# Position attention in a four-layer kernel: joined value and output weights, queries on partitions, coordinates by a split transpose

**Profile.** One profiled execution on the slowest core, in us unless ns is written; L12 is line 12 of the kernel. 1 busy time (PEld: TensorE's weight loads), 2 busy tenths in 40 slices (PEclk: granted clock), 3 DMA queues, 4 the chain that ended last, 5 costly groups with the idle time before them and its releaser, 6 DMA issues. The chain is left out here.

```text
span 6995.8 us, 71504 instructions
## 1 busy us (share of the span) xinstructions
PE 5760.9 (82%) x24900; PEld 2947.8 (42%) x24900; DVE 3808.3 (54%) x8244; ACT 2692.6 (38%) x3560; POOL 1034.3 (15%) x720
## 2 busy tenths in 40 slices
PE   5886887767788888888869896799789867798998
PEld 3544544224322222222224343465455544455567
DVE  5775776114588888888843232555355557322221
ACT  3443443114376766667653232323223324010100
POOL 2332332004301111011111111000000000212112
PEclk8887888988799999999989998899899989899999
DMA  0000001655633233232311211000000013223245
GB/s 23 13 20 14 13 20 38 216 187 191 165 39 47 35 44 42 34 50 36 39 47 48 73 48 65 6 13 19 13 10 15 13 53 108 81 75 91 78 115 137
DMA packets 369011, 415.28 MB, mean 59 GB/s; under 512 B 25696, under 2 KB 342880, under 8 KB 368480
## 3 DMA queue, kind: packets, MB, share of 16 engines
q1 hardware_dynamic: 360608, 392.58, 22.7%
q0 software_dynamic: 6144, 16.79, 0.8%
q10 hardware_dynamic: 1920, 1.57, 0.1%
HBM read 289.75 MB, written 119.54 MB: 59 GB/s over the span
## 5 line engine op out<-in xcount | busy, mean ns | idle before, releaser
L1331 DVE TENSOR_REDUCE c1b_mx<-c1b_psum 128x1 f32<-128x512 f32 x2048 | 1281.5, 682 | 177.3 <-PE c1b_psum L1204 165.2
L1297 ACT ACTIVATE c1b_pT<-c1b_psum 128x1024 f32<-128x1024 f32 x1024 | 1038.0, 1029 | 508.5 <-PE c1b_psum L1240 479.5
L1204 PE MATMUL c1b_psum<-c1b_ks,c1b_qs 48*128 48x512 bf16 x2048 | 598.5, 405 | 168.5 <-DVE c1b_mx L1331 146.7
L1254 PE MATMUL c1b_psum<-c1b_pT,c1b_v 128*32 128x512 f32 x4096 | 590.0, 646 | 0.0
L1240 PE MATMUL c1b_psum<-c1b_qs,c1b_ks 51*128 51x512 bf16 x2048 | 506.0, 397 | 57.6 <-DMA c1b_qs<-c1b_mT 54.0
L1204 PEld LDWEIGHTS c1b_psum<-c1b_ks,c1b_qs 48*128 48x128 bf16 x2048 | 140.4, 94 | 934.8 <-DVE c1b_mx L1331 745.7
L2486 PE MATMUL d_psum<-d_xT,d_w 128*128 128x512 f32 x1024 | 446.2, 596 | 1.8 <-DVE d_xT L2505 1.8
L622 POOL TENSOR_TENSOR a_gm<-a_gm,a_t 128x512 f32<-128x512 f32 x240 | 323.7, 1349 | 155.2 <-DVE a_t L610 128.5
L610 DVE SCALAR_TENSOR_TENSOR a_t<-a_ex,a_bdt,a_psum 128x128 f32<-128x128 f32 x1024 | 278.7, 342 | 91.0 <-PE a_psum L588 41.8
L2513 ACT ACTIVATE d_gate<-d_psum 128x512 f32<-128x512 f32 x128 | 76.4, 597 | 629.1 <-PE d_psum L2486 629.1
L2486 PEld LDWEIGHTS d_psum<-d_xT,d_w 128*128 128x128 f32 x1024 | 196.0, 192 | 242.8 <-issue 242.1
(11 more groups left out here) (396 smaller groups left out, 9691.5 us busy)
## 6 DMA issues: line engine op xcount, KB each, us to landing
b_w<-in_w SPq DMA_DIRECT2D x64, 1024.0 KB, 10.1
scratch_qk_parts<-c1a_parts SPq DMA_DIRECT2D x64, 384.0 KB, 2.6
c_x<-scratch_x SPq DMA_DIRECT2D x48, 512.0 KB, 3.9
d_w<-in_w SPq DMA_DIRECT2D x48, 512.0 KB, 6.0
c1b_qs<-scratch_qk_parts SPq DMA_DIRECT2D x180, 128.0 KB
c1b_ks<-scratch_qk_parts SPq DMA_DIRECT2D x180, 128.0 KB
c_w<-in_w SPq DMA_DIRECT2D x16, 1024.0 KB, 8.1
scratch_x<-c_x SPq DMA_DIRECT2D x32, 512.0 KB, 2.9
```

Source lines behind the costliest of these rows:

```text
L1204: last = nc.tensor.matmul(ps[:, bank, :], qs[rows, slot, head, m * P:(m + 1) * P], ks[rows, slot, head, :], start=True, stop=True)
L1254: last = nc.tensor.matmul(ps[32 * i:32 * i + 32, 7, :], v1[:, n % 2, m, head, :], pT[:, (4 * w + i) % RING, :], start=m == 0, stop=m == Q - 1,
L1297: prob_made(nc.scalar.activation(pT[:, t % RING:t % RING + 2, :], ps[:, bank:bank + 2, :], ACT.Exp, scale=HD ** -0.5))
L1331: tile_done(nc.vector.tensor_reduce(mx[:, g % 2, m, head % GH, half:half + 1], ps[:, bank, :], AX.X, ALU.max, negate=True))
```

**Timings so far.**

| what | us |
|---|---|
| median of 3 runs (6979.53 to 6992.18) | 6988.23 |
| profiled execution, its own time | 6997.35 |
| profiled execution, span | 6995.8 |
| TensorE matmul busy in the span | 5760.9 (82%) |
| VectorE busy | 3808.3 (54%) |
| ScalarE busy | 2692.6 (38%) |
| GpSimd busy | 1034.3 (15%) |
| expert products L1970, first and last start | 4419.4 to 5647.9 |
| squares L1817 by columns 512, 384, 256, 128: mean ns | 711, 604, 498, 391 |
| bf16 product of 512 columns L1973: mean ns | 381 |

**Task.**

```
v    = xn @ wv.T + bv                        # 512 x 256
pos  = xn @ w3d.T + b3d                      # 512 x 3, a point for each token
dist = pairwise L2 distance of pos           # 512 x 512
pr   = exp(-dist / 4), only keys at or before the query
attn = (pr @ v) / pr.sum(over keys)
so   = attn @ wo.T + bo
x    = x + so * silu(ffn(xn))                # ffn: 8 experts, top 2, and a shared one
```

**Patch.** Ahead of the loop, the value and output weights are multiplied to `wvo`, and the value bias with the output weights to `bvo`. The gate and coordinate weights share one tile `gp` and one product. The tokens' coordinates are split into three bf16 parts, transposed to 9 rows, and three products with a 0/1 matrix `axis` sum the parts and broadcast them into b0, b1 and b2, from where the squares read them directly. The value product (now with `wvo`) comes after the squares. In the mix the probabilities are the stationary operand and the values with a column of ones the moving one, so that queries lie on partitions and the sum is column 256; one instruction for each block of 128 queries divides and adds the output bias. The output product is gone.

```diff
--- before.py
+++ after.py
@@ -1669,10 +1669,13 @@
         ps = ph.psum()
         ident, ones, upto = c["ident"], c["ones"], c["upto"]
         wv, wo = ph.sb("wv", [P, KD, DM]), ph.sb("wo", [P, KD, DM])
-        bv, bo = ph.sb("bv", [P, DM]), ph.sb("bo", [P, DM])
-        w3, bias3 = ph.sb("w3", [P, KD, 3]), ph.sb("b3", [P, 3])
-        w3r = ph.sb("w3r", [P, KD, 3, P])
-        gw, gb = ph.sb("gw", [P, KD, E2]), ph.sb("gb", [P, E2])
+        bv, bo = ph.sb("bv", [P, KD]), ph.sb("bo", [P, DM])
+        bvr = ph.sb("bvr", [P, KD, P])
+
+        wvo, bvo = ph.sb("wvo", [P, KD, DM]), ph.sb("bvo", [P, DM])
+        gp, bias3 = ph.sb("gp", [P, KD, E2 + 3]), ph.sb("b3", [P, 3])
+        gb = ph.sb("gb", [P, E2])
+        axis = ph.sb("axis", [9, 3, P], BF16)
...
+            (bv[:, :], d["bv"]), (bo[:, :], d["bo"].partition_broadcast(P)),
+            (gp[:, :, E2:], rows("w3d")), (bias3[:, :], d["b3d"].partition_broadcast(P)),
+            (gp[:, :, 0:E2], rows("gate_w2")), (gb[:, :], d["gate_b2"].partition_broadcast(P)),
...
-            v = ph.sb(f"v_{i}", [P, Q, DM])
-            pb = ph.sb(f"pb_{i}", [P, 3, S])
-            npk = ph.sb(f"npk_{i}", [P, Q, 3])
+            v = ph.sb(f"v_{i}", [P, Q, DM + 1])
+            pos, npk = ph.sb(f"pos_{i}", [P, Q, 3]), ph.sb(f"npk_{i}", [P, Q, 3])
+            prem = ph.sb(f"prem_{i}", [P, Q, 3])
+            ppk = ph.sb(f"ppk_{i}", [P, Q, 3, 3], BF16)
+            ppT = ph.sb(f"ppT_{i}", [9, S], BF16)
             sq = ph.sb(f"sq_{i}", [P, 3, S])
             pr = ph.sb(f"pr_{i}", [P, Q, S])
-            rs = ph.sb(f"rs_{i}", [P, S])
-            oT = ph.sb(f"oT_{i}", [P, KD, S])
+            rs = ph.sb(f"rs_{i}", [P, Q])
...
-            g = v
+            g = v[:, :, 0:DM]
             (x_in, stored, sq_made, sq_read, up_made, relu_made, squared, weighted) = (ph.counter(f"{n}{j}") for n in (
                 "x_in", "stored", "sq_made", "sq_read", "up_made", "relu_made", "squared", "weighted"))
...
@@ -1745,66 +1750,63 @@
             yield
 
 
-            pbank = (b3, b0, b1)
+            pbank = (b0, b1, b2)
+
             @block.tensor
             def _(pe):
                 pe.wait_ge(*at["xnT"])
                 for q in range(Q):
                     for k in range(KD):
-                        nc.tensor.matmul(ps[:, b2, q * 8:q * 8 + 8], xnT[:, k, q * P:(q + 1) * P], gw[:, k, :],
-                                         start=k == 0, stop=k == KD - 1)
-                    for k in range(KD):
-                        last = nc.tensor.matmul(ps[:, b2, 64 + q * 4:64 + q * 4 + 3], xnT[:, k, q * P:(q + 1) * P], w3[:, k, :],
+                        last = nc.tensor.matmul(ps[:, b2, q * 16:q * 16 + E2 + 3], xnT[:, k, q * P:(q + 1) * P], gp[:, k, :],
                                                 start=k == 0, stop=k == KD - 1)
                 at["pk"] = T(last)
-                for r3 in range(3):
-                    if r3:
-                        pe.wait_ge(*free[pbank[r3]])
-                    for k in range(KD):
-                        last = nc.tensor.matmul(ps[:, pbank[r3], :], w3r[:, k, r3, :], xnT[:, k, :], start=k == 0, stop=k == KD - 1)
-                    T(last)
-                at["pb"] = T.n
 
             @block.vector
             def _(dve):
                 dve.wait_ge(T.sem, at["pk"])
-                V(nc.vector.tensor_copy(sc[:, :, :], ps[:, b2, 0:Q * 8].rearrange("p (q e) -> p q e", q=Q)))
+                logits = ps[:, b2, 0:Q * 16].rearrange("p (q e) -> p q e", q=Q)
+                link(dve, V, nc.vector.tensor_tensor(pos[:, :, :], logits[:, :, E2:E2 + 3],
+                                                     bias3[:, :].unsqueeze(1).broadcast_to([P, Q, 3]), ALU.add))
+                V(nc.vector.tensor_copy(sc[:, :, :], logits[:, :, 0:E2]))
                 at["sc_raw"] = V.n
-                link(dve, V, nc.vector.tensor_tensor(npk[:, :, :], ps[:, b2, 64:64 + Q * 4].rearrange("p (q e) -> p q e", q=Q)[:, :, 0:3],
-                                                     bias3[:, :].unsqueeze(1).broadcast_to([P, Q, 3]), ALU.add))
                 free[b2] = (V.sem, V.n)
-                V(nc.vector.tensor_scalar(npk[:, :, :], npk[:, :, :], -1.0, None, ALU.mult))
-                for r3 in range(3):
-                    dve.wait_ge(T.sem, at["pb"] - 2 + r3)
-                    V(nc.vector.tensor_scalar(pb[:, r3, :], ps[:, pbank[r3], :], bias3[:, r3:r3 + 1], None, ALU.add))
-                    free[pbank[r3]] = (V.sem, V.n)
-                at["pb_sb"] = V.n
-
-
-
-            @block.tensor
-            def _(pe):
-                for q in range(Q):
-                    if q % 2 == 0:
-                        pe.wait_ge(*free[b2 + q // 2])
-                    for k in range(KD):
-                        last = nc.tensor.matmul(ps[:, b2 + q // 2, q % 2 * DM:(q % 2 + 1) * DM], xnT[:, k, q * P:(q + 1) * P],
-                                                wv[:, k, :], start=k == 0, stop=k == KD - 1)
-                at["v"] = T(last)
+                link(dve, V, nc.vector.tensor_copy(ppk[:, :, 0, :], pos[:, :, :]))
+                link(dve, V, nc.vector.tensor_tensor(prem[:, :, :], pos[:, :, :], ppk[:, :, 0, :], ALU.subtract))
+                link(dve, V, nc.vector.tensor_copy(ppk[:, :, 1, :], prem[:, :, :]))
+                V(nc.vector.tensor_tensor(ppk[:, :, 2, :], prem[:, :, :], ppk[:, :, 1, :], ALU.subtract))
+                at["ppk"] = V.n
+                at["npk"] = V(nc.vector.tensor_scalar(npk[:, :, :], pos[:, :, :], -1.0, None, ALU.mult))
 
             @block.scalar
             def _(act):
                 act.wait_ge(V.sem, at["sc_raw"])
                 at["sig"] = A(nc.scalar.activation(sc[:, :, :], sc[:, :, :], ACT.Sigmoid))
 
-            @block.vector
-            def _(dve):
-                dve.wait_ge(T.sem, at["v"])
-                V(nc.vector.tensor_tensor(
-                    v[:, :, :], ps[:, b2:b2 + 2, :].rearrange("p a (q e) -> p (a q) e", q=2),
-                    bv[:, :].unsqueeze(1).broadcast_to([P, Q, DM]), ALU.add))
-                free[b2] = free[b3] = (V.sem, V.n)
-
+            @block.tensor
+            def _(pe):
+                pe.wait_ge(V.sem, at["ppk"])
+                if b3 in free:
+                    pe.wait_ge(*free[b3])
+                for q in range(Q):
+                    last = nc.tensor.transpose(ps[0:9, b3, :].bitcast(BF16)[:, q * P:(q + 1) * P],
+                                               ppk[:, q, :, :].rearrange("p a b -> p (a b)"), identb[:, :])
+                at["ppT"] = T(last)
+
+            @block.vector
+            def _(dve):
+                dve.wait_ge(T.sem, at["ppT"])
+                at["ppT_sb"] = V(nc.vector.tensor_copy(ppT[:, :], ps[0:9, b3, :].bitcast(BF16)[:, 0:S]))
+                free[b3] = (V.sem, V.n)
+
+            yield
+
+            @block.tensor
+            def _(pe):
+                pe.wait_ge(V.sem, at["ppT_sb"])
+                for r3 in range(3):
+                    pe.wait_ge(*free[pbank[r3]])
+                    last = nc.tensor.matmul(ps[:, pbank[r3], :], axis[:, r3, :], ppT[:, :], start=True, stop=True)
+                at["pb"] = T(last)
 
             for m in range(Q):
                 @block.scalar
@@ -1812,9 +1814,12 @@
                     if m:
                         act.wait_ge(sq_read.sem, m)
                     else:
-                        act.wait_ge(V.sem, at["pb_sb"])
+                        act.wait_ge(V.sem, at["npk"])
+                        act.wait_ge(T.sem, at["pb"])
                     for r3 in range(3):
-                        sq_made(nc.scalar.activation(sq[:, r3, m * P:], pb[:, r3, m * P:], ACT.Square, bias=npk[:, m, r3:r3 + 1]))
+                        sq_made(nc.scalar.activation(sq[:, r3, m * P:], ps[:, pbank[r3], m * P:], ACT.Square, bias=npk[:, m, r3:r3 + 1]))
+                    for bank in pbank:
+                        free[bank] = (sq_made.sem, 3 * m + 3)
 
                 @block.vector
                 def _(dve):
@@ -1826,6 +1831,24 @@
                     at["sq"] = V(nc.vector.tensor_scalar(pr[:, m, m * P:], pr[:, m, m * P:], TINY, None, ALU.max))
                 if m == 1:
                     yield
+
+            @block.tensor
+            def _(pe):
+                for q in range(Q):
+                    if q % 2 == 0:
+                        pe.wait_ge(*free[b0 + q // 2])
+                    for k in range(KD):
+                        last = nc.tensor.matmul(ps[:, b0 + q // 2, q % 2 * DM:(q % 2 + 1) * DM], xnT[:, k, q * P:(q + 1) * P],
+                                                wvo[:, k, :], start=k == 0, stop=k == KD - 1)
+                at["v"] = T(last)
+
+            @block.vector
+            def _(dve):
+                dve.wait_ge(T.sem, at["v"])
+                at["v_sb"] = V(nc.vector.tensor_tensor(
+                    v[:, :, 0:DM], ps[:, b0:b0 + 2, :].rearrange("p a (q e) -> p (a q) e", q=2),
```

(76 more changed lines are left out.)

**Predicted.** TensorE was taken to bound the position-attention stage. Per sequence, about 13.8 us removed and 4 us put back were said to leave 9.5 us, x 16 about 152 us, less about 8 us once: 6844 us, range 6790 to 6895.

**Effect.** Faster: a run takes 1.5% less time than it did.

The changed kernel takes 6875.97 us (median of 4 runs, 6869.83 to 6890.70) against 6987.32 us of the kernel before in 4 runs: a ratio of 0.9845, interval 0.9826 to 0.9863, 111 us less. That is clear of the spread of the runs, though under 2%. The forecast was 6844 us with a range of 6790 to 6895.

A forecast was written before the change was run, and what follows sets the result against it.

The forecast's parts named there:

- TensorE sets the pace; count its time first.: Position-attention stage, two sequences interleaved: TensorE bounds it, working 20.45 of 25 us at granted clock 0.93; the other two engines touched have slack.
- 13.8 us of TensorE time less a sequence.: TensorE work removed per sequence: gate and coordinates 1.75, broadcast 6.2, ones columns 2.3, output product 3.6 us.
- A stall of 6 us behind the squares, 2 us behind the scaled output, in all 4 us more waiting.: TensorE waits for all twelve squares, replacing roughly 4.5 us idle, and for banks after the mix; 4 us put back altogether.
- 9.5 us less for each of 16 sequences, 152 us.: Position-attention stage: net gain per sequence after removed TensorE work and added waits, multiplied over all 16 sequences.
- the shorter latency: Where a pass has one sequence in flight: dropping the wide reciprocal of 3.4 us shortens latency; no gain was sized.
- About 8 us for joining the weights.: Preamble: multiplying the weights together ahead of the loop costs about 8 us, once.
- The other side, 7050 us by a stall of 18 us: Squares' ScalarE/VectorE chain delays the other sequence's Relu; TensorE stalls 18 us a sequence at value product and mix; slower: 0.04.

**Why the prediction was right, and where a term was off.**

The main cause of the 111 us is that TensorE, which sets the pace of this stage, has less to do, above all at mix and output. With joined weights and new mix alone the kernel took 6889.41 us, 98 us less than the 6987.66 us of the kernel before. With as many products as the removed output product put back on TensorE, unread, the changed kernel went from 6875.97 to 6934.52 us. In its trace the time from one sequence's store to the next's, with two sequences interleaved (an interval below; 12 of them in the two passes), grew by the 3.5 us that these products take, with VectorE's work unchanged.

- **"TensorE sets the pace; count its time first."** Right, by the run just named.
- **"13.8 us of TensorE time less a sequence."** Too much: its busy time fell by 10.2 us (70.7 to 60.5). Two terms were mis-sized. The value product, counted as unchanged at 3.6 us, takes 6.5 us, as the clock falls to half during the wait ahead of it (granted clock 0.56 while it runs). With that wait filled with unread products it took 3.7 us and the kernel 6844.09 us, 32 us less. And the broadcast coordinates' product was priced at 7.1 us from one sequence, with a granted clock of 0.75 while it ran; in the sequence before, at 1.00, it took 5.4 us, and on average it took 6.5 us.
- **"A stall of 6 us behind the squares, 2 us behind the scaled output, in all 4 us more waiting."** Right in mechanism and nearly in size: the value product waits 5.9 us for ScalarE's squares of the coordinate differences, the first expert product 1.7 us for the scaled output, and idle time rose by 4.5 us, from 6.6 to 11.1 us a sequence, where the prediction's own terms, 6 less 4.5 plus 2, make 3.5. The idle 4.5 us taken off in exchange were read from a window of 25 us and are not all of it: they were two waits of 3.0 and 1.5 us for the other sequence's Relu work, and these did go. One wait was not foreseen, 1.5 us of the transposes for VectorE's splitting of the coordinates.
- **"9.5 us less for each of 16 sequences, 152 us."** Wrong as a multiplication, and 13.8 less 4 is 9.8, not 9.5. An interval is 5.8 us shorter, 10.2 us of work less 4.5 of waiting: 69 us in 12 intervals, where 9.5 us each would be 114. From the first load of a pass to its first store it is 26.3 us less, twice: 53 us, and the end of each pass is 2.8 us longer. So the four sequences outside the intervals bring 47 us, where 9.5 us each would be 38. Of the 26.3 us, 11.5 lie where a sequence is alone and nothing covers its steps: from the first mix matmul to the first expert matmul 20.3 us passed before (mix, wide reciprocal of 3.4 us, scaling, an output product of 6.2 us, granted clock 0.69) and 8.8 us after. 4.2 us lie ahead of the mix and 10.6 us behind, where the next sequence is interleaved. The prediction named the shorter latency and gave it no size. It made up for 9 of the 45 us by which the intervals fell short.
- **"About 8 us for joining the weights."** The time from the first weight load to the first load of x rose by 1.1 us only, and a kernel without joined weights (gate and coordinates changed alone) took 31.2 us for it, more than the 29.7 us here. In the trace the joined weights are ready at 4343.1 us, before GpSimd's constants at 4343.7 us.
- **The other side, 7050 us by a stall of 18 us.** Not of this size: the waits behind squares and scaled output together are 7.6 us. But its mechanism is real, as the run with the value product moved (below) shows.

That the time stayed within the range is in part luck. The intervals fell short by 45 us; the starts of the passes and the cheap joining gave back 16 us that have nothing to do with that.

Gate and coordinates deserve their own line. They removed some 7 us of TensorE work a sequence in the kernel before, 5.9 us once the mix is changed, and in the intervals nothing of it was left: 71.7 us with only the mix changed, 71.55 us with both. TensorE's busy time fell by 2.9 us, as the value product's slow clock took 2.9 of the 5.9, and its idle time rose by 2.8 us. Alone, this half gave 41 us (6946.81 us), on top of the mix 13 us. With the value product moved ahead of the coordinates' transposes, and so ahead of the squares, the changed kernel took 6799.43 us, 77 us less: that is what the new place of the value product cost. A wait of 4.2 us remained even then, because the other sequence's Relu instructions stand behind the squares in ScalarE's order.

**What to carry to other kernels.**

Work taken from the busiest engine counts only until the next wait: when an intermediate result is left in PSUM for its readers, ask which matmul needs those banks next and put that matmul ahead of them. In a software pipeline, price the interleaved intervals and the lone start of each pass apart, by a work sum and by a latency sum. A price read from one sample of a timeline should be checked against the granted clock of that stretch.

**What the runs showed of the hardware.**

- A wait can cost TensorE more than its length: behind a wait of 5.9 us, 16 fp32 records of 256 columns took 6.6 us instead of 3.6, and filling the wait with useless products made the kernel 32 us faster. The length of the wait alone does not settle it. Behind a wait of 1.7 us four records of 512 columns took 1.95 us, against 1.88 elsewhere; behind a wait of 1.5 us, which stood behind 16 records of 11 columns, eight of them took 5.4 us instead of 3.7.
- A stretch at half clock is paid by whichever product stands in it, and can be saved only once. Changing the mix alone made the untouched broadcast product 1.1 us a sequence faster (mean record 703 to 599 ns), and the other half of the change removes this product. In the intervals the waits of the two halves add up (1.7 + 2.8 us for 4.5), TensorE's busy time does not (7.3 + 5.0 us for 10.2): this is why gains of 98 and 41 us came to 111 together, as far as the intervals go.
- The same 12 records of 512 columns took 5.4 us in one sequence (granted clock 1.00) and 7.1 us in the next of the same kernel (0.75).
